# Reordering the last sums of a state-space scan: one state by channel ahead of the turned sum, the last three batch by batch

**Trace summary.** How to read it: one execution, slowest core, us unless ns; L and a number is a source line. 1 busy time by engine, 2 the same in 40 slices (tenths; PEclk the granted TensorE clock), 3 DMA queues, 4 the chain that set the end, 5 groups by cost and what they waited for, 6 DMA issues and landing times.

```text
span 187.5 us, 3013 instructions
## 1 busy us (share of the span) xinstructions
PE 167.4 (89%) x910; PEld 96.6 (52%) x912; DVE 147.6 (79%) x247; ACT 135.5 (72%) x311; POOL 100.9 (54%) x103
## 2 busy tenths in 40 slices
PE   7899999987789886898597999989999999999993
PEld 2344648565578554766466867664333333343332
DVE  6496999999999999999999675847677805788403
ACT  2639999999999999999999734636836606767100
POOL 7426289999999999999999600000000315520000
PEclk9999999999969999999999999999999999999998
DMA  4793387778778997889788899000000551000000
GB/s 134 172 216 83 91 297 251 228 244 277 243 240 249 270 294 231 264 254 298 279 287 248 202 200 157 3 0 2 3 0 4 140 131 48 18 3 0 0 0 28
DMA packets 23741, 28.54 MB, mean 152 GB/s; under 512 B 8185, under 2 KB 12766, under 8 KB 23726
## 3 DMA queue, kind: packets, MB, share of 16 engines
q1 hardware_dynamic: 23406, 28.19, 52.4%
q10 hardware_dynamic: 320, 0.16, 0.3%
HBM read 27.91 MB, written 0.44 MB: 151 GB/s over the span
## 4 chain that ended last, share of the span: by engine, by line
PE 47%; ACT 16%; DMA 11%; POOL 11%; issue 8%; DVE 3%; SPq 2%; POOLq 0%; ACTq 0%; DVEq 0%
PE ps L1271 21%; PE ps L1291 10%; POOL rings L476 10%; ACT scaled L561 9%; ACT rings L580 5%; DMA cr<-c_rows 4%; DMA cr<-bc_rows 4%; PE ps L1048 2%; DMA w_conv<-conv_w_dram 2%; PE ps L1059 2%; PE ps L1033 2%; PE ps L997 1%; POOL du L466 1%; PE ps L957 1%; DMA c_rows<-cb 1%
## 5 line engine op out<-in xcount | busy, mean ns | idle before, releaser
L476 POOL TENSOR_TENSOR rings<-rings,cr 128x512 f32<-128x512 f32 x63 | 77.9, 1269 | 4.7 <-DMA cr<-c_rows 4.3
L777 DVE TENSOR_TENSOR_SCAN rings<-rings,ps 128x512 f32<-128x512 f32 x63 | 72.5, 1203 | 0.1
L580 ACT ACTIVATE rings<-delta,a_neg 128x510 f32<-128x510 f32 x64 | 51.2, 883 | 0.0
L1033 PE MATMUL ps<-ident,rings 128*128 128x128 f32 x236 | 37.7, 284 | 8.2 <-POOL rings L476 6.5
L561 ACT ACTIVATE scaled<-ps,b_tok 128x128 f32<-128x128 f32 x132 | 43.8, 573 | 0.0
L660 ACT ACTIVATE si<-ps 128x512 f32<-128x512 f32 (+1 forms) x44 | 26.3, 598 | 21.6 <-PE ps L1271 21.4
L1271 PE MATMUL ps<-fd,wup 64*128 64x512 f32 (+1 forms) x136 | 39.9, 599 | 0.5 <-DVE fd L882 0.5
L1033 PEld LDWEIGHTS ps<-ident,rings 128*128 128x128 f32 x236 | 26.8, 144 | 19.0 <-POOL rings L476 9.1
L935 DVE TENSOR_TENSOR rings<-ps,si 128x512 f32<-128x512 f32 (+1 forms) x31 | 21.4, 691 | 14.1 <-ACT si L660 13.7
L498 POOL TENSOR_TENSOR fdg<-fd,gb 64x512 f32<-64x512 f32 x4 | 5.0, 1274 | 48.1 <-DMA gb<-g_rows 48.1
L1059 PE MATMUL ps<-ident,scaled 128*128 128x128 f32 x148 | 23.9, 286 | 3.9 <-ACT scaled L561 2.1
(11 more groups left out here) (224 smaller groups left out, 188.1 us busy)
## 6 DMA issues: line engine op xcount, KB each, us to landing
cr<-bc_rows SPq DMA_DIRECT2D x48, 256.0 KB, 4.1
cr<-c_rows SPq DMA_DIRECT2D x16, 256.0 KB, 4.1
br<-bc_rows SPq DMA_DIRECT2D x15, 256.0 KB, 4.6
wup<-w_up_dram SPq DMA_DIRECT2D x8, 341.0 KB, 5.1
wdn<-w_down_dram SPq DMA_DIRECT2D x4, 160.0 KB
wdn<-w_down_dram SPq DMA_DIRECT2D x4, 128.0 KB
gb<-g_rows SPq DMA_DIRECT2D x4, 128.0 KB, 4.6
delta<-g_rows SPq DMA_DIRECT2D x4, 128.0 KB, 3.8
```

The costliest lines, as they stand in the source:

```text
L476: nc.gpsimd.tensor_tensor(hc[:, q], hs[:, q], cr[:, row_slot(n)], ALU.mult).then_inc(weighted, 1)
L580: nc.scalar.activation(da[:, n % AHEAD, :, 1:L], delta[:, k, :].rearrange("p (b l) -> p b l", b=B)[:, :, 1:L], ACT.Exp, scale=a_neg[:, k * ...
L777: nc.vector.tensor_tensor_scan(driven(q) if n == K * N - 1 else hs[:, q, :], da[:, n % AHEAD].rearrange("p b l -> p (b l)"), driven(q), 0. ...
L1033: last = nc.tensor.matmul(by_token[:, ::-1] if n // N % 2 else by_token, hc[:, q % BODY, t * P:(t + 1) * P], ident[:], start=False, stop=n ...
```

**Starting point.**

| | before |
|---|---|
| median of 3 runs | 189.35 us (189.28, 189.35, 193.89) |
| profiled execution | 189.27 us, span 187.5 us |
| granted TensorE clock, mean | 0.988 |
| PE busy | 167.4 us (89%) |
| VectorE busy | 147.6 us (79%) |
| ScalarE busy | 135.5 us (72%) |
| GpSimd busy | 100.9 us (54%) |

**Reference program.**

```python
# x: (2, 16, 16, 64); four directions k, 16 states each, 128 channels, 256 tokens per batch
def step(h, inp):
    dt, bt, ct, ut = inp
    h = jnp.exp(dt[..., None] * A) * h + (dt * ut)[..., None] * bt[:, None, :]
    return (h, jnp.einsum('bdn,bn->bd', h, ct))
ys = jax.vmap(_selective_scan)(xs, delta, A, Bst, Cst, Ds)   # each adds Dv * u
y = ys.sum(0)
y = jnp.transpose(y, (0, 2, 1)).reshape(b, h, w, -1)
y = y * jax.nn.silu(z)
return y @ out_proj_w
...
x = x + _L0_conv_ref(_gn(x), ...)
t = _to_tokens(x)
t = t + _L1_attn_ref(_ln_t(t), ...)      # windowed attention
t = t + _L1_ffn_ref(_ln_t(t), ...)       # 8 experts, top 2
```

**Modification.** On ScalarE the copy of the token-ordered sum goes ahead of the exponential of state 63. On TensorE state 58 is summed ahead of the turn of state 63's input. After the loop state 59 is added by channel first, with the products that now start the two banks, then the sum is turned back on top of it, then state 60 is added. States 61, 63 and 62 are added for batch 0, then for batch 1; the projection of batch 0 stands between states 63 and 62 of batch 1. A new wait guards the bank that held `du` for the fed states.

```diff
--- before.py
+++ after.py
@@ -568,6 +568,11 @@
             softplus(0)
             nc.scalar.preload_act_table_set("exp_and_others")
 
+            def keep_sum():
+
+                act.wait_ge(summed, K * N - BY_CHANNEL)
+                nc.scalar.activation(y_tok, ps[:, BANK_Y, :], ACT.Copy).then_inc(ytok_kept, 1)
+
             def body(k, i):
 
                 if i == 0:
@@ -576,6 +581,8 @@
                 for q in range(BODY):
                     n = k * N + BODY * i + q
                     wait(act, scanned, n - AHEAD + 1)
+                    if n == K * N - 1:
+                        keep_sum()
                     col = BODY * i + q
                     nc.scalar.activation(da[:, n % AHEAD, :, 1:L],
                                          delta[:, k, :].rearrange("p (b l) -> p b l", b=B)[:, :, 1:L], ACT.Exp,
@@ -621,8 +628,6 @@
             states_loop(body)
 
 
-            act.wait_ge(summed, K * N - BY_CHANNEL)
-            nc.scalar.activation(y_tok, ps[:, BANK_Y, :], ACT.Copy).then_inc(ytok_kept, 1)
             nc.scalar.preload_act_table_set("silu_and_others")
             act.wait_ge(z_ready, 1)
             nc.scalar.activation(zs[:], ps[:, BANK_QK, :], ACT.Silu).then_inc(z_done, 1)
@@ -1041,11 +1046,12 @@
                 for b in range(B):
                     for t in (2 * b, 2 * b + 1):
                         nc.tensor.matmul(ps[:, BANKS_YT[b], (t % 2) * P:(t % 2 + 1) * P], y_tok[:, t * P:(t + 1) * P],
-                                         ident[:], start=t % 2 == 0, stop=False, is_transpose=True, skip_group_check=True)
+                                         ident[:], start=False, stop=False, is_transpose=True, skip_group_check=True)
 
             def sum_by_channel(n, b, last_state=False):
 
-                last = nc.tensor.matmul(ps[:, BANKS_YT[b], 0:L], flip[:], hc[:, n % BODY, b * L:(b + 1) * L], start=False,
+                last = nc.tensor.matmul(ps[:, BANKS_YT[b], 0:L], flip[:], hc[:, n % BODY, b * L:(b + 1) * L],
+                                        start=n == K * N - BY_CHANNEL,
                                         stop=last_state, skip_group_check=True)
                 if last_state:
                     last.then_inc(y_ready, 1)
@@ -1083,6 +1089,8 @@
             def body(k, i):
                 for q in range(BODY):
                     n = k * N + BODY * i + q
+                    if n == K * N - 1:
+                        sum_state(q - LAG, n - LAG)
                     if n >= BODY:
                         wait(pe, scanned, n - BODY + 1)
                         if n in SCALED:
@@ -1096,7 +1104,7 @@
                     elif n == 6:
                         pe.wait_ge(rows_kept, 2)
                         dt_product(3)
-                    if n >= LAG:
+                    if LAG <= n < K * N - 1:
                         sum_state(q - LAG, n - LAG)
                     if n in TURN_AT:
                         j = TURN_AT.index(n)
@@ -1171,23 +1179,32 @@
             spread_b(0, DIRECT)
             pe.wait_ge(diag_ready, K // 2)
             states_loop(body)
-            turn_back()
-            for n in range(K * N - BY_CHANNEL, K * N - 2):
-                pe.wait_ge(weighted, n + 1)
-                for b in range(B):
-                    sum_by_channel(n, b)
-            for b in range(B):
-                pe.wait_ge(last_weighted, b + 1)
-                sum_by_channel(K * N - 1, b)
-                pe.wait_ge(weighted, K * N - 1)
-                sum_by_channel(K * N - 2, b, True)
-            pe.wait_ge(out_in, 16)
-            for b in range(B):
+            pe.wait_ge(b_used, used_through(K * N - 1))
+            def project_out(b):
+
                 pe.wait_ge(yg_ready, b + 1)
                 for t in (2 * b, 2 * b + 1):
                     last = nc.tensor.matmul(ps[:, b, (t % 2) * C:(t % 2 + 1) * C], yg[:, t * P:(t + 1) * P], w_out[:], start=True,
                                             stop=True)
                 last.then_inc(op_ready, 1)
+
+            for n in range(K * N - BY_CHANNEL, K * N - 3):
+                pe.wait_ge(weighted, n + 1)
+                for b in range(B):
+                    sum_by_channel(n, b)
+                if n == K * N - BY_CHANNEL:
+                    turn_back()
+            for b in range(B):
+                pe.wait_ge(weighted, K * N - 2)
+                sum_by_channel(K * N - 3, b)
+                pe.wait_ge(last_weighted, b + 1)
+                sum_by_channel(K * N - 1, b)
+                if b:
+                    pe.wait_ge(out_in, 16)
+                    project_out(0)
+                pe.wait_ge(weighted, K * N - 1)
+                sum_by_channel(K * N - 2, b, True)
+            project_out(1)
             for b in range(B):
                 nc.tensor.matmul(ps[:, 5 + b, 0:2 * WIN], ident[:], band[:].rearrange("p t l -> p (t l)"), start=True,
                                  stop=True)
```

**Estimate beforehand.** TensorE was taken to bound the end of the loop; 0.45 us gained and 0.6 us paid made about +0.1 us, giving 189.45 us, range 188.9 to 190.0 us, within 2%: 0.98.

**After the run.** New time over old: 1.018, so slower.

| | before | after |
|---|---|---|
| median | 189.32 us of 4 runs (189.28 to 193.89) | 192.80 us of 4 runs (192.71 to 193.97) |
| ratio, after to before | | 1.018 [1.0147, 1.0212] |
| profiled execution, span | 189.27 us, 187.5 us | 192.84 us, 191.0 us |
| PE busy | 167.4 us | 172.2 us |
| DVE busy | 147.6 us | 147.3 us |

The kernel took 3.5 us more, outside the range of the prediction. VectorE and ScalarE did the same work within 0.3 us; only TensorE is busy for longer, by 4.8 us. Its two more `MATMUL` records (912 against 910) are no more work: both programs issue 31 warm-up products, dummy products that only keep TensorE busy, and the trace of the kernel before has records of 29 of them.

A forecast was written before the change was run, and what follows sets the result against it.

The forecast's parts named there:

- a term of 0.1 us for the end of the loop: TensorE's fixed queue after the last scan: 0.45 us gained, 0.6 us paid for batch 0's projection, about +0.1 us.
- the early gain: End of loop: state 58's sum fills TensorE's idle time before the last turn, so TensorE should be free at about 102.5.
- The rival slower way: ScalarE's copy waits for state 58's sum beyond 0.7 us slack, delaying last exponential, scan and products 0.5 us or more: 190.1 us.

**Why the prediction was wrong in its sum, and what it had right at the end of the loop.**

**Main cause.** The measured 3.5 us are not the price of the edit. In the profiled execution 3.27 us of them lie ahead of the first scan, in unchanged code, because TensorE's clock rose late: the trace's first full-clock record begins at 13.99 us, against 5.56 us in the kernel before. Six passes of the convolution took 4.38 us where the kernel before took 2.84 us, and they began 1.73 us late. Run again, the same changed program took 190.31 us as the median of twelve executions, its profiled execution had those passes in 2.84 us, and the ratio of its nine executions below 191 us to the kernel before was 1.0025 [0.9996, 1.0054]. With nine instead of three warm-up products behind the first transpose, in both kernels, no execution of the twenty was above 191 us, and the medians differ by 0.29 us (190.32 against 190.03 us). The traces put the price of the edit at 0.28 to 0.39 us: eight of them, of these kernels and their variants, agree within 0.03 us on the loop (85.56 to 85.59 us) and within 0.02 us on all that follows the layer norm's first transpose (75.48 to 75.50 us), and differ only ahead of the first scan and at the end of the loop.

**Step that failed: the start was taken as fixed.** The prediction added a term of 0.1 us for the end of the loop to the median before, 189.35 us, and gave a range of 188.9 to 190.0 us, as if all else stood still; it put the start at nothing without a reason, and the start measured 3.27 us. For each program has two groups of times, about 3 us apart. The kernel before had one execution of 193.89 us among its first three, and that was the visible hint. A range that allowed for it would have had a second, smaller share near 192.5 to 194 us. In the first comparison all four executions of the changed kernel were in the upper group; run again, 3 of 12 were, against 3 of 29 of the kernel before beside it and 3 of 23 in a later set. Of the four only the profiled one shows its clock; the others are put there by their times. Whether the changed program falls into that group more often stays open (7 of 16 executions against 7 of 56 in all, most of the excess from the first four); that it needn't is shown. That the ratio of 1.018 still lies within the 2% that the prediction named is luck.

The Trainium skill, page "TensorE: Matmul & The Clock Gate", section "What's actually happening", says that the monitor which releases the clock runs freely and isn't reset when a kernel begins, so that the time of the rise differs from run to run, by half a microsecond either way. The traces agree that it differs: with the same work on TensorE from 1.19 to 5.6 us, the clock was up for the small products at 5.64 us in one and not for those at 5.61 us in the other. They don't agree on the size: the same changed program had its rise at 13.99 us and, run again, at 4.22 us, and the measurement decides. No run here shows the monitor itself. The same section puts the cost of the ramp under 1% of a typical kernel's span; here the late rise alone added 3.27 us to a span that came to 191.0 us, 1.7%, and the measurement decides.

**The end of the loop: right mechanism, small term short.** The prediction said that the early gain ends in a wait for the last scan, and that the projection of batch 0, put between the last products, costs about 0.6 us of which 0.45 are won elsewhere: about 0.15 us in its times, rounded to 0.1. Measured were 0.28 to 0.39 us. Shown:

- TensorE did wait for state 63's first weighted half. From the start of state 60's products to the start of state 63's, 1.87 us passed (107.28 to 109.15) for three products of about 0.45 us, so about 0.5 us of waiting, as forecast. But a part of it was a wait for GpSimd's state 61 (weight loads idle for 0.37 us ahead of 108.28), and the forecast had none there.
- From the first product of state 63 to the gating of batch 1 it took 2.96 us (109.15 to 112.11), forecast 2.87 (105.83 to 108.70), and it began 1.71 us behind the scan's start, forecast 1.67. These two bits, 0.09 and 0.04 us, and the forecast 0.15 us make the 0.28 us of the two first traces. In the pair with nine warm-up products it is 0.39 us, as there the old end of the loop takes 7.73 us from the last scan's start to the layer norm, and not 7.82 us; the changed one takes 8.12 us where it took 8.10 us. The forecast was worked out from the longer of the two.
- The projection's place is the cause. With it moved behind the sums, the time from the last scan's start to the layer norm fell from 8.12 to 7.61 us, below the 7.73 us of the kernel before with the same nine warm-up products. With state 61 also ahead of the wait, it fell to 7.18 us. The rival, that the last products as they come from GpSimd and VectorE set this end whatever TensorE's order, is refuted: it expected no change. Each of these two lengths is from one trace, and the medians (189.60 and 189.44 us, against 189.78 us of the kernel before beside them) don't tell the kernels apart.

**The rival slower way did not happen.** The prediction named as the way to a slower kernel that ScalarE's copy of the token-ordered sum, now ahead of the last exponential, pushes the last scan. It didn't. The exponential ended at 106.73 us, 0.71 us ahead of the scan at 107.44; forecast 0.7. The whole loop, from first to last scan, took 85.57 us against 85.56.

**What to carry to other kernels.**

Before a difference is put down to an edit, set the two timelines side by side and find the first mark at which they part; if that lies in unchanged code, run the same program again before looking for a mechanism. Where a tuned kernel's executions fall into two groups, give the forecast two groups as well, and make the start equal in both kernels when a few tenths are to be compared. At a serial end, put ahead of the last arrival only what fits in the wait for it (state 61's product did, 0.43 us won), and don't put work that has a free place later between that arrival and its consumer (the projection did, 0.5 us lost).

**What the runs showed of the hardware.**

- Nine warm-up products with 4.4 us of work almost without a gap (1.19 to 5.6 us) had brought the clock up in the profiled execution of the kernel before, and not in the changed kernel's. There it came up only inside the convolution, at 13.99 us, though TensorE was busy for at least 0.97 of each us between. Run again the same program had it at 4.22 us, and the kernel before without any warm-up products at 9.06 us.
- With six more warm-up products behind the first transpose, 0 of 44 executions of four kernels were above 191 us, against 14 of 72 of the kernel before and the changed kernel with three. The four profiled executions among the 44 had the clock up by 4.30 to 5.49 us, so that the further products keep the rise from being late is shown by the times alone.
- The granted-clock column doesn't show a late rise, as the trace's clock records begin only with it: the changed kernel's mean is 0.991, the kernel before's 0.988. It reads 1.00 where the products take twice as long, and 0.50, which is 1.2 GHz, later in the same trace, where four transposes take 1.06 us instead of 0.60. The changed kernel, windows of 1 us (length, PE busy, granted clock, DMA share, GB/s), then its timeline:

```profile
6.00:7.00 1.00, 0.97 (x5) 1.00 1.05 229
...
96.00:97.00 1.00, 1.00 (x6) 0.50 0.69 246
```

```profile
96.62 1.06 PE L1038 MATMUL ps<-ident,rings 128*128 128x128 f32 x4
```

  At the start the clock has therefore to be read from the length of equal products. That the slow start is the 1.2 GHz level is inferred from its factor, the passes of the convolution being 0.85 us apart instead of 0.43, and from the first full-clock record, which falls between the last slow and the first fast of them.
- That dip from about 96 to 99 us followed a pause of TensorE of 1.66 us (93.87 to 95.53). The kernel before had one too, at 54 to 56 us (0.50), some us behind a stretch in which TensorE was busy for 0.95 of 2 us (50 to 52 us). Neither shows in the time: from first to last scan both loops took 85.6 us, and the two loops measured with nine warm-up products behind the first transpose, without any such dip (mean granted clock 1.00), took 85.6 us too.
